# Gated addition by chunk, stores by couples of tiles, and the MLP's deviation taken by token

### What is the reference?

```python
h = layernorm(x) * (1 + ca) + sa
x = x + ga * attention(h)                  # 16 heads, [2, 2048, 256], float32
h = layernorm(x) * (1 + cb) + sb
x = x + gb * ffn(h)                        # two layers, each:
    #   x = x + local_attention(shift_token(x)) @ wo
    #   h = shift_token(x); h = (h - mean) / sqrt(var + 1e-5) * lg + lb
    #   a, g = split(h @ w1 + b1);  x = x + (a * gelu(g)) @ w2 + b2
return x
```

### What was edited?

The gated addition is done by VectorE for each chunk of the last layer, right after that chunk's output is added to `xf`. The transposed output goes in couples of tiles: four transposes fill one bank of 128x512, VectorE copies the even couples and ScalarE the odd ones, and one DMA of 256 KB stores a couple, with eight buffers. In the MLP's layer norm the variance comes out by token (128x4, four matmuls with the squares as the stationary side), so that square root and reciprocal work on 128x4; four matmuls against the identity (`ln_rows`) spread the result over 128x512 in PSUM, after `up` of tile 3. GpSimd's addition of the two halves of the squares is in the kernel before as well; it stays.

```diff
         def sum_variance(pe, n, par, done):
             pe.wait_ge(sq_summed, done)
-            pe.wait_ge(ln_sd, n + 1)
-            pe.matmul(psum[:, 1, :], ones_ln[:], lns[par][:, 0, :], start=True, stop=True).then_inc(ln_var, 1)
+            pe.wait_ge(ln_r, n * 3)
+            for t in range(T // P):
+                mm = pe.matmul(psum[:, 1, t:t + 1], lns[par][:, 0, t * P:(t + 1) * P], ones_ln[:, 0:1], start=True, stop=True)
+            mm.then_inc(ln_var, 1)
+
+        def ln_rows(pe, n, par):
+            pe.wait_ge(ln_r, n * 3 + 1)
+            for t in range(T // P):
+                mm = pe.matmul(psum[:, 1, t * P:(t + 1) * P], lnr[par][:, 4 + t:5 + t].broadcast_to([P, P]), identf[:], start=True, stop=True)
+            mm.then_inc(ln_row, 1)
...
         def ln_variance(pe, n, par):
...
-            for h in range(HALVES):
-                mm = pe.matmul(psum[:, 1, :], ones_ln[:], lns[par][:, h, :], start=(h == 0), stop=(h == HALVES - 1))
+            for t in range(T // P):
+                for h in range(HALVES):
+                    mm = pe.matmul(psum[:, 1, t:t + 1], lns[par][:, h, t * P:(t + 1) * P], ones_ln[:, 0:1], start=(h == 0), stop=(h == HALVES - 1))
...
-            act.activation(lnr[par][:], psum[:, 1, :], ACT.Sqrt, bias=epst[:, 0:1]).then_inc(ln_sd, 1)
+            act.activation(lnr[par][:, 0:T // P], psum[:, 1, 0:T // P], ACT.Sqrt, bias=epst[:, 0:1]).then_inc(ln_sd, 1)
...
         def ln_inverse(dve, n, par):
             dve.wait_ge(ln_sd, n + 2)
+            dve.reciprocal(lnr[par][:, 4:8], lnr[par][:, 0:4]).then_inc(ln_r, 1)
+
+        def ln_gain(dve, n, par, gain):
+            dve.wait_ge(ln_row, n + 1)
             dve.wait_ge(ln_sq, n + 1)
-            dve.reciprocal(lnr[par][:], lnr[par][:]).then_inc(ln_r, 1)
...
-                dve.scalar_tensor_tensor(lnc[par][:, h, :], lnc[par][:, h, :], gain(h), lnr[par][:],
+                dve.scalar_tensor_tensor(lnc[par][:, h, :], lnc[par][:, h, :], gain(h), psum[:, 1, :],
...
+            for k in range(1, OUT_COUPLES, 2):
+                copy_out(act, lambda dst, src: act.activation(dst, src, ACT.Copy), k)
...
                     op.then_inc(y_read, 1)
+                    if l == LAYERS - 1:
+                        dve.wait_ge(y_read, m + 2)
+                        b, at = divmod(c, CHUNKS)
+                        for h in range(HALVES):
+                            xs = xT[:, b, h, at * T:(at + 1) * T]
+                            op = dve.scalar_tensor_tensor(xs, xf[:, h, columns(b, at * T, T)], mod[:, 10 + h, b:b + 1], xs, ALU.mult, ALU.add)
+                        op.then_inc(fin_ok, 1)
...
-            for b in range(B):
-                for h in range(HALVES):
-                    op = dve.scalar_tensor_tensor(xT[:, b, h, :], xf[:, h, columns(b, 0, N)], mod[:, 10 + h, b:b + 1], xT[:, b, h, :], ALU.mult, ALU.add)
-                op.then_inc(fin_ok, 1)
-            for t in range(B * KT):
-                dve.wait_ge(ot_full, t + 1)
-                if t >= 4:
-                    dve.wait_ge(stored[t % 4], 16 * (t // 4))
-                dve.tensor_copy(tok_out[t % 4], psum[:, t % 4, 0:D]).then_inc(ot_tok, 1)
+            for k in range(0, OUT_COUPLES, 2):
+                copy_out(dve, dve.tensor_copy, k)
...
                         if has_next and t == NORM_AT:
                             sum_variance(pe, q0 + c + 1, 1 - par, l * (ALL_CHUNKS - 1) + c + 1)
+                        if has_next and t == NORM_AT + 1:
+                            ln_rows(pe, q0 + c + 1, 1 - par)
                         if t >= 2:
                             down(m, t - 2)
...
-            for t in range(B * KT):
-                b, at = divmod(t, KT)
-                if at == 0:
-                    pe.wait_ge(fin_ok, b + 1)
-                if t >= 4:
-                    pe.wait_ge(ot_tok, t - 3)
-                for h in range(HALVES):
-                    mm = pe.transpose(psum[:, t % 4, h * P:(h + 1) * P], xT[:, b, h, at * P:(at + 1) * P], identf[:])
+            for k in range(OUT_COUPLES):
+                b, at = divmod(k, KT // 2)
+                pe.wait_ge(fin_ok, k // 2 + 1)
+                if k >= 8:
+                    pe.wait_ge(ot_tok[k % 2], (k - 8) // 2 + 1)
+                for t in range(2):
+                    for h in range(HALVES):
+                        cols = slice((2 * at + t) * P, (2 * at + t + 1) * P)
+                        mm = pe.transpose(psum[:, k % 8, (t * HALVES + h) * P:(t * HALVES + h + 1) * P], xT[:, b, h, cols], identf[:])
                 mm.then_inc(ot_full, 1)
```

More of the change, by code:

```diff
@@ L272, in adaln_block @@
             sem("mid_" + n) for n in ("mu", "c", "sqd", "var", "sd", "rs", "row", "gain", "done"))
-        x_summed, sq_summed = sem("x_summed"), sem("sq_summed")
+        x_summed, sq_summed, ln_row = sem("x_summed"), sem("sq_summed"), sem("ln_row")
         w_in = [sem(f"w_in{s}") for s in range(2)]
@@ L283, in adaln_block, with copy_out @@
         rcp_ok = sem("rcp_ok")
-        ot_full, ot_tok = sem("ot_full"), sem("ot_tok")
-        stored = [sem(f"stored{i}") for i in range(4)]
+        ot_full, ot_tok = sem("ot_full"), [sem(f"ot_tok{i}") for i in range(2)]
+        stored = [sem(f"stored{i}") for i in range(8)]
         mask_f_view = lp[:, 0:MASKS, :]
-        tok_out = [lpT[:, i].rearrange("p s n -> p (s n)") for i in range(4)]
+        tok_out = [lpT[:, 2 * i:2 * i + 2].rearrange("p t s n -> p (t s n)") for i in range(4)]
+        tok_out += [lp[:, 2 * i:2 * i + 2, :].rearrange("p t n -> p (t n)") for i in range(4)]
+        OUT_COUPLES = B * KT // 2
+        def copy_out(eng, copy, k):
+            eng.wait_ge(ot_full, k + 1)
+            if k >= 8:
+                eng.wait_ge(stored[k % 8], 16 * (k // 8))
+            copy(tok_out[k % 8], psum[:, k % 8, :]).then_inc(ot_tok[k % 2], 1)
         lw_in, l1_in, msk_in, msk_ok = sem("lw_in"), sem("l1_in"), sem("msk_in"), sem("msk_ok")
@@ L459, in ln_variance @@
             pe.wait_ge(ln_sq, n + 1)
-            pe.wait_ge(ln_sd, n + 1)
-            for h in range(HALVES):
-                mm = pe.matmul(psum[:, 1, :], ones_ln[:], lns[par][:, h, :], start=(h == 0), stop=(h == HALVES - 1))
+            if n >= 1:
+                pe.wait_ge(ln_r, n * 3)
+            for t in range(T // P):
+                for h in range(HALVES):
+                    mm = pe.matmul(psum[:, 1, t:t + 1], lns[par][:, h, t * P:(t + 1) * P], ones_ln[:, 0:1], start=(h == 0), stop=(h == HALVES - 1))
             mm.then_inc(ln_var, 1)
@@ L483, in ln_inverse @@
             dve.wait_ge(ln_sd, n + 2)
+            dve.reciprocal(lnr[par][:, 4:8], lnr[par][:, 0:4]).then_inc(ln_r, 1)
+        def ln_gain(dve, n, par, gain):
+            dve.wait_ge(ln_row, n + 1)
             dve.wait_ge(ln_sq, n + 1)
-            dve.reciprocal(lnr[par][:], lnr[par][:]).then_inc(ln_r, 1)
-        def ln_gain(dve, n, par, gain):
-            dve.wait_ge(ln_r, n * 3 + 1)
             for h in range(HALVES):
-                dve.scalar_tensor_tensor(lnc[par][:, h, :], lnc[par][:, h, :], gain(h), lnr[par][:],
+                dve.scalar_tensor_tensor(lnc[par][:, h, :], lnc[par][:, h, :], gain(h), psum[:, 1, :],
                                          ALU.mult, ALU.mult).then_inc(ln_r, 1)
             dve.wait_ge(ln_r, n * 3 + 3)
-        def ln_scale(dve, n, par, dst, gain, shift):
-            ln_inverse(dve, n, par)
-            ln_gain(dve, n, par, gain)
-            for h in range(HALVES):
-                op = dve.tensor_scalar(dst(h), lnc[par][:, h, :], shift(h), None, ALU.add)
-            op.then_inc(ln_done, 1)
         def xt(place):
@@ L701, in _ @@
                 phase_end(sp, PH_L0 + l * 2 + 1)
-            for t in range(B * KT):
[L704 to L707, removed]
+            for k in range(OUT_COUPLES):
+                b, at = divmod(k, KT // 2)
+                sp.wait_ge(ot_tok[k % 2], k // 2 + 1)
+                sp.dma_start(out[b, 2 * at * P:2 * (at + 1) * P, :].rearrange("(t p) d -> p t d", p=P),
+                             tok_out[k % 8].rearrange("p (t d) -> p t d", d=D)).then_inc(stored[k % 8], 16)
+            for i in range(8):
+                sp.wait_ge(stored[i], 16 * (OUT_COUPLES // 8))
             sp.sem_inc(bar_left, 1)
@@ L1868, in shifted_src @@
                     return lambda h: xf[:, h, columns(c // CHUNKS, c % CHUNKS * T, T, shifted=h)]
-                def pe_mlp_prologue():
-                    ln_mean(pe, q0, shifted_src(0))
-                    ln_variance(pe, q0, 0)
                 def up_tile(w, h, j, t):
@@ L1907, in pe_mlp_prologue @@
                     ln_variance(pe, q0, 0)
+                    ln_rows(pe, q0, 0)
                     pe.wait_ge(w_lo, (l + 1) * PARTS)
```

### What does the profiler show before the change?

How to read it: one execution, slowest core, us unless ns; L and a number is a source line. 1 busy time by engine, 2 the same in 40 slices (tenths; PEclk the granted TensorE clock), 3 DMA queues, 4 the chain that set the end, 5 groups by cost and what they waited for, 6 DMA issues and landing times.

```text
span 4602.6 us, 67601 instructions
## 1 busy us (share of the span) xinstructions
PE 4363.0 (95%) x25656; PEld 2581.1 (56%) x25656; DVE 3227.0 (70%) x4408; ACT 2179.2 (47%) x3539; POOL 2726.2 (59%) x1215
## 2 busy tenths in 40 slices
PE   7999999999999999999999999969999897999898
PEld 5455454454554544545545455447777675777665
DVE  5777877777778777777787777446665455666455
ACT  5445444444444444444444444436666344666442
POOL 2867667677676676776776866834554233454332
PEclk7999999999999999999999999979999998999999
DMA  2000000000000000000000000010000100000001
GB/s 78 7 11 10 11 11 6 11 15 7 11 15 7 11 6 13 13 7 11 15 7 11 6 16 7 1 60 1 0 1 1 38 1 19 1 1 1 0 1 37
DMA packets 81402, 55.75 MB, mean 12 GB/s; under 512 B 48532, under 2 KB 71016, under 8 KB 81128
## 3 DMA queue, kind: packets, MB, share of 16 engines
q1 hardware_dynamic: 81128, 51.92, 4.2%
HBM read 30.66 MB, written 4.19 MB: 8 GB/s over the span
## 4 chain that ended last, share of the span: by engine, by line
PE 70%; DVE 11%; ACT 9%; POOL 5%; issue 4%; DMA 1%; POOLq 1%; SPq 0%; ACTq 0%; DVEq 0%
PE psum L1576 18%; PE psum L1588 16%; PE psum L1543 8%; PE psum L1758 6%; POOL accp L760 3%; PE psum L1520 3%; PE psum L1888 2%; PE psum L1804 2%; PE psum L1528 2%; PE psum L1818 2%; ACT lp L1001 2%; DVE mx L1188 2%; PE psum L1607 2%; PE psum L1901 2%; PE psum L1795 2%
## 5 line engine op out<-in xcount | busy, mean ns | idle before, releaser
L760 POOL TENSOR_TENSOR accp<-accp,prob 128x1024 f32<-128x1024 f32 x704 | 1769.2, 2513 | 431.3 <-ACT prob L925 349.6
L925 ACT ACTIVATE prob<-psum 128x1024 f32<-128x1024 f32 x1024 | 1017.6, 1025 | 1449.4 <-PE psum L1576 1440.2
L1188 DVE TENSOR_REDUCE mx<-psum 128x1 f32<-128x512 f32 x1984 | 1275.7, 684 | 403.3 <-PE psum L1543 360.8
L1588 PE MATMUL psum<-prob,vv 128*64 128x512 f32 x4096 | 992.3, 605 | 0.0
L1543 PE MATMUL psum<-kh,qh 64*128 64x512 f32 x2048 | 495.1, 473 | 38.6 <-DVE mx L1188 31.3
L1588 PEld LDWEIGHTS psum<-prob,vv 128*64 128x64 f32 x4096 | 248.6, 136 | 490.8 <-issue 420.5
L791 POOL TENSOR_TENSOR lp<-lp,lrcp 128x1024 f32<-128x1024 f32 x128 | 242.6, 1895 | 450.7 <-DVE lrcp L1348 450.7
L1543 PEld LDWEIGHTS psum<-kh,qh 64*128 64x128 f32 x2048 | 205.1, 185 | 505.9 <-DVE mx L1188 425.3
L1576 PE MATMUL psum<-nm,one 64*128 64x512 f32 x2048 | 428.3, 408 | 14.5 <-ACT prob L925 6.9
L1576 PE MATMUL psum<-qh,kh 64*128 64x512 f32 x2048 | 412.0, 391 | 0.0
L1576 PE MATMUL psum<-qh,kl 64*128 64x512 f32 x2048 | 411.7, 391 | 0.0
(11 more groups left out here) (217 smaller groups left out, 6832.8 us busy)
## 6 DMA issues: line engine op xcount, KB each, us to landing
kl<-kl SPq DMA_DIRECT2D x64, 256.0 KB, 3.8
wqk<-L_attn_Wq SPq DMA_DIRECT2D x64, 64.0 KB, 2.0
rot_l<-const_rot SPq DMA_DIRECT2D x2, 2048.0 KB, 8.9
out<-lpT SPq DMA_DIRECT2D x32, 128.0 KB, 1.7
wqkv_l<-L_ffn_wqkv SPq DMA_DIRECT2D x4, 768.0 KB, 9.9
w_l<-L_ffn_w SPq DMA_DIRECT2D x4, 618.0 KB
wqk<-L_attn_Wk SPq DMA_DIRECT2D x32, 64.0 KB, 2.0
wv_p<-L_attn_Wv SPq DMA_DIRECT2D x16, 128.0 KB, 2.3
```

The source lines that it names most:

```text
L760: pool.tensor_tensor(acc_p[cp][:], first[:], prob[kt % PRING][:], ALU.add).then_inc(pool_sum, 1)
L925: act.activation(prob[t % PRING][:], psum[:, S_BANK + 2 * (t % 2):S_BANK + 2 * (t % 2) + 2, :].rearrange("p a b -> p (a b)"), ACT.Exp, sca ...
L1188: dve.tensor_reduce(mx4[:, e, qt, c:c + 1], ps, AX_X, ALU.max).then_inc(ring_free, 1)
L1588: mm = pe.matmul(psum[j * DH:(j + 1) * DH, O_BANK, :], vv[:, kt, s * DH:(s + 1) * DH], prob[t % PRING][:, j * T:(j + 1) * T], start=(kt == ...
```

### How long did it take before?

| what | value |
|---|---|
| median of three runs | 4602.03 us (4600.99 to 4605.74) |
| the profiled execution: own time, span | 4604.39 us, 4602.6 us |
| PE, DVE, ACT, POOL busy | 95%, 70%, 47%, 59% |
| chain that ended last, share by engine | PE 70%, DVE 11%, ACT 9%, POOL 5% |
| 4574 to 4602.6 us: granted TensorE clock | 0.68 |
| 4579 to 4602.6 us: DMA queue that stores `out` | 4.20 MB, 54.3% of 16 engines' time |
| square root of 128x512 before each reciprocal, of 128x4 in the earlier norm stage | 0.69 us, 0.26 us |

### Faster or slower?

Change in run time: -0.36%.

| what | before | after |
|---|---|---|
| median | 4603.75 us (4598.28 to 4605.74, six runs) | 4586.67 us (4582.22 to 4589.24, six runs) |
| ratio, 95% interval | | 0.9964 (0.9951 to 0.9977) |
| span of the profiled execution | 4602.6 us | 4580.4 us |

The kernel became 17 us faster, 16.6 us by the ratio (10.6 to 22.6 us by its interval).

The account below looks back on a forecast made before the run. It took VectorE and the stores to set the pace at the end, TensorE in the two MLP stages. Terms of -15 + 2 + 7 = -6 us gave 4596 us, with a range of 4588 to 4603 us.

Parts of the forecast that it names:

- The end: Behind the last chunk: the gated addition shrinks to about 1.5 us, the stores become the limit, a gain of 15 us.
- The matmuls that spread the inverse deviation: In the MLP chunks: TensorE's wait for `ug_l` absorbs nearly all of about 1.05 us in each of 14 chunks; 2 us left.
- the reciprocal: In the MLP layer norm: its 3.35 us go, but in steady chunks it ends before `uf` of tile 3 could start anyway.
- The gated additions in the chunks: Second MLP: gated addition delays GpSimd's sum of squares, for which TensorE waits, by about 1 us; seven chunks, 7 us cost.
- The norm of the first chunk: In the two MLP prologues: removing the reciprocal helps, variance by token and rows at the low clock give it back, 0 us.
- The way in which it could have ended slower: MLP: rows not absorbed (14 us instead of 2), gated addition 1.5 us a chunk dearer than counted; about 4618 us.

### Why the prediction missed

The measured outcome is a gain of 16.6 us by the ratio (0.9964), and its main cause is the end: from the last addition to `xf` to the last instruction it takes 19.71 us in place of 33.47 us, 13.8 us less. The MLP chunks add a gain of about 5 us from the new layer norm and a cost of about 3 us from the gated additions. The prediction said 6 us in all. The direction was right; of the terms, the end was nearly right and both MLP terms were wrong.

**The end: predicted 15 us of gain, measured 13.8 us.** The argument was that the gated addition shrinks to one chunk's and that the stores become the limit, 13 us of full use of the DMA engines. Both hold: the DMA engines run full from the first store on, at 333 GB/s, and in all they were in use for 12.8 us. One detail failed: TensorE was to transpose earlier chunks during the last additions, but every engine first meets at the barrier that ends the MLP stage. TensorE waits there 3.09 us, and VectorE then waits 1.32 us for the first transposes, which is about what the term is short. By parts, with the gated addition put back behind the last chunk the end took 25.96 us, so copying and storing by couples is worth 7.5 us and moving the gated addition 6.3 us. With four buffers in place of eight it took 21.22 us. With VectorE copying alone it took 20.17 us: the second copying engine hardly matters.

**The matmuls that spread the inverse deviation: predicted +2 us, measured about -5 us over both MLPs.** This is the step that failed. It said that `ln_rows`, four matmuls and 1.05 us of TensorE a chunk, is absorbed by TensorE's wait for `ug_l`, and that this is all. The absorption is right. What was missed is that the chain behind that wait got shorter too, so that a chunk fell from 27.93 to 27.56 us, and to 27.57 us in both MLPs with the norm by token as the only change. Over all chunks the first MLP fell from 222.20 to 219.51 us; the second fell from 225.18 us, with the new end and the old norm, to 222.92 us. The reason is not the reciprocal, which was off the path as predicted. It is where the gain, the multiplication by the inverse deviation, reads its third operand. Before, the gain read two SBUF tensors while GpSimd computed `ug_l` of tile 3, and that `ug_l` took 1.73 us; now it reads one from PSUM, and `ug_l` takes 1.30 us. VectorE's next step beside it, `hn_h`, shortens from 2.63 to 2.21 us, and `uf` and `ug_l` of tile 4, for which TensorE waited, come that much earlier. With that operand put back into SBUF, and nothing else changed, `ug_l` took 1.73 us, `hn_h` 2.63 us, and the chunk 28.00 us. Against 27.93 us that is +0.07 us a chunk, 1 us in all: the matmuls absorbed and nothing won, as the forecast had it.

**The gated additions in the chunks: predicted +7 us, measured +3 us.** The step was that the squares and their sum come 1 us later in each chunk, since 1.5 us of VectorE stand in front. The centring does start 1.45 us later, but ScalarE's squares only 0.34 us later. Before, the centring was done 3.27 us after the addition to `xf` began, but the squares started at 4.41 us, 1.1 us later. ScalarE had the gelu of tile 1 to do first, and the gelu waited for TensorE. That slack was there to be read in the timeline. A chunk grew from 27.93 to 28.28 us with the new end alone, and the whole MLP by 2.9 us, of which 0.9 us are the last chunk's (23.00 against 22.11 us).

**The norm of the first chunk: predicted 0, measured -1.51 and +1.25 us.** The sum of the two is near 0, but this is luck: it adds two opposite cases, and neither is 0. In the first MLP TensorE's granted clock was 1.00 from the first mean matmul on, these four matmuls took 1.96 us as before, and the norm took 12.98 us against 14.49. In the second MLP the clock was still 0.54 over the mean matmuls, they took 3.75 us, and the norm took 15.74 us. In the last microseconds ahead of the mean matmuls it was 0.50 to 0.53 in both. Over the six profiles with the new norm, five of the twelve such stretches took about 12.98 us and seven 15.6 to 15.7 us. The mean matmuls come before any changed instruction of the stretch, so this part is not the new norm's own work. Why the clock rises later there in some of these stretches, and in none of the four with the old norm, was not tried and stays open.

The two wrong terms make the miss: 7 us for the spreading matmuls and 4 us for the gated additions, less 1 us at the end, is the 10 us between the predicted 6 and the measured 16. The way in which it could have ended slower (matmuls not absorbed, gated additions dearer than counted) did not occur in any run.

### What carries over to other kernels?

When work on one engine is put in front of a chain, follow the chain to the first engine that was not waiting for it: the slack there (1.1 us here) comes off the cost. When VectorE and GpSimd work side by side, count the SBUF operands of VectorE's instruction: to move one of two to PSUM left it at 1.40 us and made the neighbour's instruction 0.43 us shorter. For a tail of transposes and stores, look first at how full the DMA engines are. Stores of 256 KB in place of 128 KB, with eight buffers in place of four, shortened the time from the first store to the end from 22.3 to 14.8 us; eight buffers in place of four gave 1.5 us of this, and a second copying engine half a microsecond at most.

### What did the runs show of the hardware?

- VectorE's `scalar_tensor_tensor` of 128x512 with two SBUF tensors slows a GpSimd `tensor_tensor` that starts while it runs (1.73 against 1.30 us, with about 0.6 us of overlap) without being slower itself (1.40 us for the pair in either form).
- VectorE's `tensor_scalar` from SBUF to SBUF, 0.88 us for the pair of 128x512 when GpSimd is idle, takes 1.4 to 2.6 us beside GpSimd's instructions.
- The reciprocal of 128x512 took 3.35 us and of 128x4 0.18 us; spreading the small one over 128x512 on TensorE took 1.05 us at full clock and 2.08 us at half.
- Stores of 256 KB with eight buffers moved 333 GB/s once under way, stores of 128 KB with four buffers 216 GB/s.
- The stretch ahead of the first MLP, the same code in all kernels, ended between 3566.0 and 3578.1 us. A difference of a few microseconds in the whole is therefore better read from stretches. Steady chunks of one form repeat within 0.05 us from kernel to kernel, all chunks of the first MLP within 0.4 us (219.51 to 219.93 us with the new norm), the new end within 0.3 us (19.64 to 19.92 us) and the old one within 0.9 us (32.54 and 33.47 us).
